# A new planned order for all engines of a cross-attention and expert kernel, and other hands for some copies

## The diff under test

Every entry of `TIMES` is another, so the order of steps may differ on every engine. `SPLIT_BY_DVE` has half 3 in place of half 0. `MOVED_BY_ACT` differs in 54 of 128 places and has 76 ones where it had 94. `RING`, the banks, the jobs' sequence (`JOBS`) and every instruction are as before.

```diff
-SPLIT_BY_DVE = (0, 2, 4, 6, 7)
+SPLIT_BY_DVE = (2, 3, 4, 6, 7)
...
-MOVED_BY_ACT = tuple(c == "1" for c in "11100101111110111111110110101001111011010101110101101111100101100111011101100111111111111111010101111011110101111100111111011111")
+MOVED_BY_ACT = tuple(c == "1" for c in "00100111010010000011110011111100101101000101011011110010111101010010011110101101011111111111111111000001100111100101110010010111")
...
-        "load_weight": (987, 1492, 2958, 3305, 10222, 10264),
-        "weight": (739, 1129, 2710, 2943, 5142, 5248, 13612, 13766),
-        "weight_lo": (853, 1243, 2824, 3056, 5268, 5361, 13737, 13942),
-        "load_context": (320,),
-        "load_rest": (400,),
...
+        "load_weight": (1300, 2166, 2709, 3955, 9623, 9668),
+        "weight": (860, 1213, 2231, 2999, 5112, 5207, 12702, 12797),
+        "weight_lo": (970, 1620, 2575, 3821, 5498, 5498, 12971, 13262),
+        "load_context": (1345,),
+        "load_rest": (1120,),
...
-        "turn": (4351, 4400, 4515, 4630, 4914, 4949, 5145, 5204, 5292, 5473, 5927, 5982, 6108, 6143, 6269, 6355, 6597,
...
+        "turn": (4467, 4490, 4595, 5089, 5112, 5228, 5262, 5354, 5391, 5465, 5564, 5598, 6480, 6514, 6630, 6664,
...
-        "pv": (6736, 6750, 7023, 7500, 8033, 8409, 8421, 9132, 9144, 9178, 10190, 10746, 11458, 11470, 11579, 12420,
...
+        "pv": (7036, 7082, 8005, 8072, 8118, 8934, 9174, 9241, 9633, 9679, 10790, 10836, 10903, 10970, 11016,
...
-        "out": (15120, 15215, 15306, 15514, 15629, 15743, 16003, 16147, 16320, 16551, 16677, 16780, 24070, 24167,
...
+        "out": (14038, 14129, 14238, 14433, 14542, 14697, 15177, 15268, 15384, 15612, 15850, 15994, 24005, 24164,
...
-        38502, 38845, 38915, 38983, 39051, 39120, 39190, 39258, 39331),
...
+        37342, 37410, 37478, 37546, 37614, 37685, 37753, 37821, 37889),
```

More of the change, by code:

```diff
@@ L60 @@
 LN_ORDER = tuple(range(NT))
-MOVED_BY_ACT = tuple(c == "1" for c in "11100101111110111111110110101001111011010101110101101111100101100111011101100111111111111111010101111011110101111100111111011111")
+MOVED_BY_ACT = tuple(c == "1" for c in "00100111010010000011110011111100101101000101011011110010111101010010011110101101011111111111111111000001100111100101110010010111")
 TIMES = {
-        "job": (409, 455, 933, 983, 1232, 1325, 1416, 1507, 1597, 1688, 1779, 1894, 1940, 2033, 2124, 2286, 2471,
[5 rows of a table removed]
[L70 to L75, removed]
-        "load_weight": (987, 1492, 2958, 3305, 10222, 10264),
-        "weight": (739, 1129, 2710, 2943, 5142, 5248, 13612, 13766),
-        "weight_lo": (853, 1243, 2824, 3056, 5268, 5361, 13737, 13942),
-        "load_context": (320,),
-        "load_rest": (400,),
[L81 to L87, removed]
[5 rows of a table removed]
-        "mask": (3955, 4080, 4130, 4180, 4441, 4507, 4572, 4638, 4861, 4927, 5063, 5128, 5390, 5529, 5600, 5744, 5988,
[8 rows of a table removed]
-        "exp": (4019, 4142, 4210, 4342, 4519, 4633, 4778, 4856, 4939, 5063, 5509, 5636, 5717, 5797, 5878, 5959, 6132,
[8 rows of a table removed]
-        "invert": (4230, 4426, 4745, 5047, 5194, 5727, 5888, 6144, 6397, 6678, 7259, 7583, 7796, 7985, 8382, 8596,
[4 rows of a table removed]
-        "norm": (4258, 4306, 4453, 4501, 4772, 4831, 5075, 5133, 5221, 5280, 5756, 5815, 5918, 5976, 6173, 6232, 6464,
[8 rows of a table removed]
-        "turn": (4351, 4400, 4515, 4630, 4914, 4949, 5145, 5204, 5292, 5473, 5927, 5982, 6108, 6143, 6269, 6355, 6597,
[8 rows of a table removed]
-        "move": (4432, 4470, 4598, 4703, 4992, 5017, 5212, 5417, 5463, 5590, 6039, 6086, 6202, 6213, 6388, 6504, 6853,
[8 rows of a table removed]
-        "load_stack": (11419, 12706, 14873, 16812),
[3 rows of a table removed]
-        "o_hi": (8161, 9334, 11726, 13459, 16903, 17860, 21043, 23922),
-        "o_lo": (8256, 9418, 11793, 13599, 16983, 17951, 21134, 23989),
-        "load_res": (14076, 22231),
-        "raw": (13603, 13643, 13683, 13723, 15302, 15528, 15835, 19041, 19198, 19568, 20416, 20545, 21119, 21248,
[4 rows of a table removed]
-        "split": (15008, 15071, 15132, 18826, 18986, 19353, 20201, 20264, 20851, 20914, 21938, 22163, 22701, 22764,
[4 rows of a table removed]
-        "split_lo": (15161, 15386, 15693, 18899, 19057, 19426, 20274, 20404, 20977, 21107, 22011, 22236, 22774, 23033,
[4 rows of a table removed]
-        "out": (15120, 15215, 15306, 15514, 15629, 15743, 16003, 16147, 16320, 16551, 16677, 16780, 24070, 24167,
-        24258, 24487, 24578, 24669, 24940, 25031, 25122, 25396, 25486, 25577),
-        "hidden": (18215, 18407, 18594, 18662, 18925, 19019, 19117, 19185, 19495, 19565, 19645, 19713, 20297, 20385,
[8 rows of a table removed]
-        "act_hi": (18763, 19289, 20098, 20977, 22001, 22587, 23293, 23999, 25769, 26406, 27300, 27885, 28434, 29047,
-        29534, 30083, 30633, 31182, 31732, 32282, 32831, 33444, 33930, 34480, 35030, 35579, 36129, 36678, 37228,
-        37778, 38327, 38877),
-        "act_lo": (18844, 19414, 20217, 21065, 22120, 22709, 23377, 24134, 25877, 26499, 27451, 28031, 28563, 29130,
-        29680, 30229, 30779, 31328, 31878, 32428, 32977, 33527, 34076, 34626, 35176, 35725, 36275, 36824, 37374,
-        37924, 38473, 39023),
-        "value": (19253, 19335, 19836, 19998, 20102, 20229, 20590, 20741, 20809, 21059, 21127, 21764, 21844, 22050,
[8 rows of a table removed]
-        "add": (19483, 19610, 19956, 20141, 20351, 20426, 20690, 20914, 20989, 21483, 21624, 21864, 21992, 22189,
[8 rows of a table removed]
-        "final": (30791, 30971, 31011, 31087, 39406, 39482, 39558, 39634),
-        "res_bias": (14722, 14853, 15031, 15516, 22904, 23211, 23340, 23470),
-        "out_evac": (15431, 15877, 16469, 16912, 24381, 24792, 25245, 25730),
[6 rows of a table removed]
-        "logits": (17906, 26923),
-        "logits_evac": (18213, 27229),
-        "logits_turn": (18321, 27338),
-        "logits_sum": (18360, 27440),
-        "router_exp": (18401, 27491),
-        "route": (18437, 18978, 19349, 27747, 28251, 28934),
@@ new lines @@
+        "job": (460, 504, 1040, 1084, 1314, 1408, 1503, 1597, 1691, 1785, 1880, 1972, 2049, 2143, 2237, 2332, 2496,
[5 rows of a table added]
+        "round": (537, 955, 1117, 1165, 1620, 1902, 1960, 2326, 2374, 2432, 2572, 2845, 2903, 2951, 3311, 3369,
+        3417, 3682, 3964, 4422, 4829, 5622, 7950, 8615, 8887, 9153, 9394, 9623, 10084, 10705, 13028, 13853),
+        "evac": (601, 1019, 1181, 1240, 2026, 2092, 2158, 2390, 2449, 2516, 2695, 2918, 2984, 3044, 3384, 3450,
+        3510, 3755, 4162, 4549, 4970, 5797, 5938, 6221, 6621, 7084, 7562, 8023, 8688, 8959, 9233, 9458, 9687,
@@ new lines @@
+        10169, 11004, 11474, 12016, 12508, 13100, 13932),
+        "store": (2106, 2211, 2530, 2998, 4243, 4630, 5050, 5877, 10249, 11085, 13181, 14013),
+        "load_weight": (1300, 2166, 2709, 3955, 9623, 9668),
[3 more added lines that the diff above has]
+        "load_rest": (1120,),
+        "load_tokens": (5632, 5677),
+        "ln_stats": (1350, 1451, 1552, 1653, 6086, 6315, 6983, 8105),
@@ new lines @@
+        "ln_rstd": (1465, 1566, 1921, 1975, 6201, 6532, 7531, 8340),
+        "ln_apply": (1754, 1800, 1980, 2218, 7348, 8260, 8306, 8515),
+        "sel": (2015,),
+        "sel_split": (4229,),
+        "score": (3951, 4205, 4522, 5155, 5508, 6557, 7161, 7572, 8151, 8670, 8991, 9416, 10139, 10715, 11049,
[5 rows of a table added]
+        "mask": (4026, 4060, 4094, 4128, 4297, 4344, 4392, 4440, 4616, 4663, 4711, 4758, 5247, 5295, 5342, 5390,
[8 rows of a table added]
+        "exp": (4077, 4126, 4176, 4225, 4362, 4480, 4540, 4600, 4680, 4887, 4947, 5008, 5562, 5680, 5740, 5801,
[8 rows of a table added]
@@ new lines @@
+        "invert": (4269, 4290, 4806, 4847, 4962, 5083, 5755, 5997, 6416, 6691, 7393, 7759, 7861, 8090, 8097, 8655,
[4 rows of a table added]
+        "norm": (4294, 4340, 4385, 4430, 4831, 4887, 4944, 5000, 5056, 5112, 5168, 5225, 5781, 5837, 6255, 6311,
[8 rows of a table added]
+        "turn": (4467, 4490, 4595, 5089, 5112, 5228, 5262, 5354, 5391, 5465, 5564, 5598, 6480, 6514, 6630, 6664,
[8 rows of a table added]
+        "move": (4515, 4813, 4813, 5138, 5172, 5302, 5339, 5413, 5450, 5525, 5624, 5671, 6540, 6574, 6746, 6888,
[8 rows of a table added]
+        "load_stack": (10703, 11980, 14118, 15644),
[3 rows of a table added]
@@ new lines @@
+        "o_hi": (8221, 10192, 11053, 13345, 16203, 18860, 20530, 23532),
+        "o_lo": (8594, 10661, 12848, 13518, 16286, 19919, 23117, 23688),
+        "load_res": (13396, 22517),
+        "raw": (12508, 13441, 14073, 15934, 16922, 17047, 17172, 17561, 18259, 18418, 19010, 19281, 19671, 19796,
[4 rows of a table added]
+        "split": (13985, 15384, 16859, 17361, 17608, 18217, 18809, 19019, 19470, 19522, 20241, 20961, 21012, 21382,
[4 rows of a table added]
+        "split_lo": (16788, 16913, 17038, 17427, 18125, 18284, 18876, 19147, 19537, 19662, 20307, 21069, 21362,
[4 rows of a table added]
@@ new lines @@
```

(20 more changed lines are left out.)

## What the kernel has to compute

```python
# per core: x, ctx (1024, 512), 16 heads of 32, fp32
q = layernorm(x) @ Wq + bq;  k = ctx @ Wk + bk;  v = ctx @ Wv + bv
scores = where(abs(key - query) <= 128, q @ k.T / sqrt(32), -1e9)      # per head
x = x + (softmax(scores) @ v) @ Wo + bo
h = layernorm(x)
sel_probs = sigmoid(h @ expert_sel.T)                                   # 16 experts
gates = top4(sel_probs) / sum(top4) * route_scale
x = x + sum over the 4 chosen experts of gate * (relu(h @ keys[e]) @ values[e])
```

## Where the time went without the edit

| | before |
|---|---|
| time, median of 3 runs | 408.13 us (406.53 to 408.49) |
| the profiled execution: its time, its span | 410.37 us, 408.3 us |
| span of the 8 cores | 403.1 to 408.3 us |
| TensorE (PE) busy | 389.8 us, 95% |
| VectorE (DVE) busy | 273.6 us, 67% |
| ScalarE (ACT) busy | 206.2 us, 50% |
| GpSimd (POOL) busy | 182.1 us, 45% |
| mean granted TensorE clock | 0.987 on the slowest core |

### Its profile

One profiled execution on the slowest core, in us unless ns is written; L12 is line 12 of the kernel. 1 busy time (PEld: TensorE's weight loads), 2 busy tenths in 40 slices (PEclk: granted clock), 3 DMA queues, 4 the chain that ended last, 5 costly groups with the idle time before them and its releaser, 6 DMA issues.

```text
span 408.3 us, 7050 instructions; the slowest of 8 cores (403.1 to 408.3 us)
## 1 busy us (share of the span) xinstructions
PE 389.8 (95%) x2238; PEld 298.4 (73%) x2238; DVE 273.6 (67%) x706; ACT 206.2 (50%) x505; POOL 182.1 (45%) x229
## 2 busy tenths in 40 slices
PE   7999979999799998999999999999999999999996
PEld 5767757676566766776777777887888888888884
DVE  2744585766667776778886845586976655556665
ACT  3434695376778778677776744023233333332320
POOL 2402174342343546954456576232554445445530
PEclk9998999999899999999999999999999999999999
DMA  8963324000139855934113151112333633333302
GB/s 207 234 166 118 128 100 136 1 2 2 35 121 196 199 154 166 249 93 84 51 28 98 33 180 53 51 35 70 108 100 94 191 103 104 104 97 86 101 0 103
DMA packets 38451, 42.69 MB, mean 105 GB/s; under 512 B 3328, under 2 KB 23808, under 8 KB 38416
## 3 DMA queue, kind: packets, MB, share of 16 engines
q1 hardware_dynamic: 37552, 40.68, 35.9%
q10 hardware_dynamic: 864, 1.57, 1.0%
HBM read 34.90 MB, written 6.82 MB: 102 GB/s over the span
## 4 chain that ended last, share of the span: by engine, by line
PE 82%; DMA 5%; SPq 3%; DVE 2%; ACT 2%; issue 2%; POOL 1%; DVEq 0%; ACTq 0%; POOLq 0%
PE bank L1143 22%; PE bank L1168 21%; PE bank L1066 9%; PE bank L1009 7%; PE bank L1018 6%; PE bank L1105 6%; PE bank L1086 5%; DMA raw_weight<-L_xattn_Wq_dram 3%; PE bank L1050 3%; PE bank L1031 2%; DMA x<-x_dram 2%; SPq L540 1%; PE bank L1123 1%; SPq L551 1%; SPq L572 1%
## 5 line engine op out<-in xcount | busy, mean ns | idle before, releaser
L947 DVE SCALAR_TENSOR_TENSOR x<-bank,gates,x 128x512 f32<-128x512 f32 x128 | 90.8, 745 | 52.1 <-PE bank L1168 51.5
L669 POOL TENSOR_SCALAR probs<-probs,row_inv 128x384 f32<-128x384 f32 (+1 forms) x128 | 71.4, 571 | 84.4 <-DVE row_inv L860 84.1
L732 ACT ACTIVATE probs<-neg_scores,neg_max 128x384 f32<-128x384 f32 (+1 forms) x128 | 75.0, 591 | 10.3 <-DVE neg_max L851 10.3
L851 DVE CUSTOM_DVE_ANT_0 neg_scores<-bank,window 128x384 f32<-128x384 f32 (+1 forms) x128 | 63.8, 516 | 12.0 <-PE bank L1050 7.7
L687 POOL TENSOR_TENSOR values_lo<-raw_expert,values_hi 128x512 fp32r<-128x512 f32 x32 | 41.3, 1290 | 45.0 <-ACT values_hi L770 45.0
L1066 PE MATMUL bank<-ident,probs 128*128 128x128 f32 x352 | 55.7, 281 | 3.6 <-POOL probs L669 2.6
L687 POOL TENSOR_TENSOR keys_lo<-raw_expert,keys_hi 128x512 fp32r<-128x512 f32 x32 | 41.4, 1293 | 39.1 <-ACT keys_hi L770 39.1
L514 ACT COPY probs_t<-bank 128x384 f32<-128x384 f32 (+1 forms) x94 | 40.4, 455 | 36.3 <-PE bank L1066 34.0
L1066 PEld LDWEIGHTS bank<-ident,probs 128*128 128x128 f32 x352 | 41.6, 143 | 18.8 <-issue 11.2
L778 ACT ACTIVATE active_hi<-bank 128x512 fp32r<-128x512 f32 x32 | 19.1, 598 | 64.1 <-PE bank L1143 44.0
L1168 PE MATMUL bank<-values_hi,active_hi 128*128 128x512 f32 x128 | 51.2, 400 | 0.1
(11 more groups left out here) (122 smaller groups left out, 657.9 us busy)
## 6 DMA issues: line engine op xcount, KB each, us to landing
raw_expert<-L_ffn_keys_dram SPq DMA_DIRECT2D x32, 256.0 KB, 2.9
raw_expert<-L_ffn_values_dram SPq DMA_DIRECT2D x32, 256.0 KB, 2.7
stack_k<-k_scratch SPq DMA_DIRECT2D x12, 320.0 KB, 7.3
stack_q<-q_scratch SPq DMA_DIRECT2D x12, 256.0 KB, 4.8
c_in<-ctx_dram SPq DMA_DIRECT2D x4, 512.0 KB, 8.6
x_in<-x_dram SPq DMA_DIRECT2D x4, 512.0 KB, 8.5
k_scratch<-k_stage SPq DMA_DIRECT2D x4, 512.0 KB, 3.2
q_scratch<-q_stage SPq DMA_DIRECT2D x4, 512.0 KB, 7.6
```

What stands on the lines that cost most here:

```text
L669: pool.tensor_scalar(p, p, row_inv[:, u % RING:u % RING + 1], 1.0, ALU.mult, ALU.mult).then_inc(normed, 1)
L732: act.activation(probs[:, u % RING, lo:hi], neg_scores[:, u % NSM, lo:hi], ACT.Exp, bias=neg_max[:, u % RING:u % RING + 1], scale=-1.0, ac ...
L851: dve.tensor_tensor_reduce(out=neg_scores[:, u % NSM, lo:hi], in0=bank[score_ring(u)][:, lo:hi], in1=window[:, lo:hi], scale=-SCALE, scala ...
L947: dve.scalar_tensor_tensor(out=x2[blk][:, t, :], in0=bank[value_ring(n * TB + t)][:], scalar=gates[:, blk, t, e:e + 1], in1=x2[blk][:, t, ...
```

## On the chip

Faster: a run takes 4.4% less time than it did.

The changed kernel takes 389.78 us (median of 4 runs, 389.20 to 390.22) against 408.16 us, a ratio of 0.956 with a 95% interval of 0.953 to 0.959: 18.4 us faster. In the profiled executions the slowest core went from 408.3 to 388.2 us. The kernel before also had one core some 3 us behind the others, so the medians of the cores are the better pair: 404.6 and 387.4 us, 17.2 us apart.

A forecast was written before the change was run, and what follows sets the result against it. TensorE was taken to bound the kernel where the change acts. From 408.1 us, 7.5 us of gains (2.0 + 3.0 + 2.5) were subtracted and 3.0 us for new gaps added, giving 403.6 us; predicted 403.5 us, range 396 to 410.

The forecast's parts named there:

- TensorE bounds the kernel, and from 200 us on nothing can be won: Where the change acts: TensorE busy almost all the time; from 200 us no gap, twelve expert matmuls taking 2.72 us each time.
- Idle time of 11.5 us between 20 and 200 us and a low clock are all that can be won, and 7.5 us of it will be: Before about 200 us: only TensorE gaps and low clock winnable; 2.0 us start, 3.0 us at 100 us, 2.5 us rest.
- the 2.0 us that I named as one of the two worst: TensorE's idle between 20 and 200 us: 2.0 and 3.4 us of it said to lie in the two worst stretches.
- the clock: In the two worst stretches between 20 and 200 us: granted clocks of 0.91 cost about 1.8 us each.
- The start gives 2.0 us: At the kernel's start: 2.0 us of the 7.5 us gain counted.
- The wait for the Wq load: TensorE's single 2.0 us wait for wq_lo, behind a Wq load of 14.06 us that earlier issue could bring forward.
- 3.0 us of new gaps, as a table of fixed order has them somewhere: Somewhere in the new order: 3.0 us lost to gaps, GpSimd's longer time over weight 0 and VectorE's 18 extra copies.
- The table promises 14.4 us, and I don't take that at its word: At the table's last value: begins 14.4 us earlier; not believed, as the old table had been early at the first output matmul.
- the old drift: At the first output matmul: old table planned 151.2 us, the trace has it at 161.87 us.
- shorter planned transposes: In the new table: much of its promised figure comes from transposes planned shorter, which change no work.
- The strongest way to the slower side: TensorE waits for masks and copies, and the time is 415 us: Transposes and context work nearer producers: 1.8 us clock loss in each of two stretches, 6 us more gaps; slower chance 0.18.

## Looking back

### Why the prediction was wrong

The main cause of the measured 18.4 us is the new order of the steps as a whole, above all ahead of the first output matmul. With the new table alone, and the copies and weights divided as before, the kernel took 394.7 us, 13.9 us under before. The new division of the copies alone took 409.4 us, which is nothing. On top of the new table it and the new hands for the weights are worth about 2 us: with the table alone the cores with a clock of 0.996 to 1.000 took 389.2 us, and the cores of the changed kernel 387.1 us. The rest of the 4.9 us between the two times is a lower clock on cores 0 to 3 of that run. The matmuls of TensorE are the same 2238 in every one of these runs. What shrank is the time between their starts. Counted between the same matmuls by the median of the 8 cores, and without work that was only moved, about 14 of 17.0 us were won ahead of the first output matmul, 1 us from there to the first expert matmul, and 1.5 us behind that.

Point by point:

- *TensorE bounds the kernel, and from 200 us on nothing can be won.* TensorE did bound it, and the expert matmuls kept their 2.72 us for twelve. The second half came close: behind the first expert matmul (188 us in the kernel before) only about 1.5 us were won. With the new order only for what it plans ahead of the first output matmul the kernel took 396.4 us, 6.6 us more than with all of it; but on the median core 4.4 us of that were missing when the first output matmul began, mostly since 3 us of work came ahead of it again.
- *Idle time of 11.5 us between 20 and 200 us and a low clock are all that can be won, and 7.5 us of it will be.* This is the step that failed, by size: with the 3.0 us set against it, 4.5 us of net gain were forecast, and 18.4 us were measured. It failed twice. First, the visible idle time went almost whole: from 20 to 200 us it fell from 11.5 to 0.9 us on the slowest core. (The stretch from 40 to 60 us, with 2.3 us, had more of it than the 2.0 us that I named as one of the two worst.) Second, I read the busy share of the matmuls as if it were work. A 512-column matmul is recorded as 390 ns busy while its successor can start 227 ns after it, so up to 163 ns of waiting at each step vanish inside "busy". Between the slowest cores, 11.1 of the 20.1 us came out of busy time. The stretch from 120 to 140 us, before and after, shows it (busy us and instructions of PE, PEld, DVE, ACT and POOL, then clock and DMA):

```profile
120.00:140.00 20.00, 20.00 (x162) 13.90 (x161) 14.45 (x53) 14.77 (x44) 9.56 (x18) 1.00 0.76 176
120.00:140.00 20.00, 20.00 (x146) 16.05 (x145) 17.45 (x54) 15.75 (x43) 10.35 (x18) 1.00 0.69 172
```

TensorE is busy for 20.0 of 20 us in both, and its weight loads for 13.9 and 16.1 us; in the expert stretch they are busy for 16.6 in every 20 us. The mix of matmuls differs between such stretches, so this is a hint and not a measure. About 3 us of a median core are the clock (mean 0.991 to 0.999 of 404.6 us), which I had sized well enough.

- *The start gives 2.0 us.* On a typical core it gave nothing: the first v projection starts at 57.3 us before and 57.1 us after. The wait for the Wq load and its slow clock did go, but the first k projections came later (12.7 and 13.0 us) and the lag was filled up by 57 us. Only the slowest core of before, which was late from the start, gained some 3 us there.
- *3.0 us of new gaps, as a table of fixed order has them somewhere.* They weren't there. The idle of TensorE ahead of the first output matmul is down to the start-up and waits of 0.6 us and less.
- *The table promises 14.4 us, and I don't take that at its word.* This was the second failure. The old table was 7 us too early at the first output matmul (planned 151.2 us, median 158.2 us); the new one is true to 0.6 us (planned 140.4 us, median 141.0 us), and on core 0 the planned begins of norms, transposes, copies and masks of block 0 agree with the trace to 0.3 us in the median (1.1 us at most), where the old ones are 4 to 5.3 us too early by the end of it. I took the old drift as a reason to distrust the new figure, and put that figure down to shorter planned transposes. They are planned at 0.34 instead of 0.35 us for three. What changed is that the old table leaves 0.12 us for a pv step and 0.51 us for a group of row scores, and the new one 0.56 and 0.73 us, where the traces have 0.55 to 0.57 and 0.73 us. A change that gives a plan the durations of the trace is a change of just that drift. The measured shift at the end is 17.0 us. Behind the first output matmul the distrust was in place: there the table promises another 3.6 us (from 10.8 to 14.4), none of which came, and at the last value step the new plan is 4.0 us too early (the old one 6.6 us).
- *The strongest way to the slower side: TensorE waits for masks and copies, and the time is 415 us.* It didn't happen with the planned order, but it is what a small disturbance of it does. With only the probability transposes put forward, the kernel took 408.9 us; with the copies put forward too, 419.0 us.

How does the order do it? The traces show two things. First, TensorE's queue no longer reaches a step before its input. The two x transposes on one bank stood side by side and cost 1.8 and 1.1 us, the first v projection 1.6 us for the low weights. Put back into the new order, these places cost 9.7 us (399.5 us), more than twice their own 3.9 us of waiting: VectorE alone stood idle for 3.4 us, as its queue had the copies of two transposes first that now came later, and TensorE then waited 2.2 us for what VectorE did behind them. Second, the other engines are further ahead when TensorE comes: on core 0 after 100 us, 48 units instead of 40 had been scored and masked, and VectorE had been busy for 51.3 instead of 41.4 us between 40 and 100 us:

```profile
40.00:100.00 60.00, 55.30 (x411) 39.16 (x409) 41.36 (x138) 40.18 (x114) 24.91 (x41) 0.97 0.19 63
```

is the kernel before (PE, PEld, DVE, ACT, POOL, then clock and DMA), and the kernel after is

```profile
40.00:100.00 60.00, 59.26 (x466) 43.98 (x465) 51.28 (x174) 43.24 (x127) 27.56 (x48) 1.00 0.25 88
```

The two can't be had apart. Taking the three waits of that kind out of the old order by moving five steps gave nothing (410.9 us), as 2.5 us of waits for masks came in their place, and giving the old order the new one's longer time between norm and transpose cost 10.5 us (417.9 us). With only the probability transposes put forward in the new order, their waits for the copies that free their banks cost 19.1 us. Shown is that the gain belongs to the whole order. That the durations in the plan made it good is argued from the drift and from the 0.12 us for pv steps that take 0.57 us, and not shown, since no plan with other durations was made. Which property of the old order was at fault stays open.

### What to carry to other kernels

Size what an engine with pipelined instructions can still give back from the pitch of their starts, or from the weight loads' busy time beside a stretch that is known to be dense, and not from the idle time. Where every engine runs a fixed order, compare the plan's begins with the trace first: the old plan drifted by 7 us at the first output matmul, and nearly all of that came back on top of what the new plan promised there. Hold the durations in a plan against the trace, kind by kind: a new plan deserves to be believed as far as they match. Don't mend such an order by moving one kind of step; five steps of TensorE moved cost 9.7 us, and one kind moved cost 19 us, so plan all queues again. And before a difference between two runs is put down to the edit, compare cores with the same granted clock: here more than half of 4.9 us was the clock.

### What the runs showed of the hardware that was not expected

An idle stretch of 1.6 us on TensorE was followed by the low clock. On core 0 of the kernel before, 1.58 us of idle for the low part of Wv is followed by these matmuls (start, us, what):

```profile
57.43 0.63 PE L1018 MATMUL bank<-wv_hi,c_t_lo 128*128 128x512 f32 x1
57.86 0.63 PE L1018 MATMUL bank<-wv_hi,c_t_hi 128*128 128x512 f32 x1
...
60.00 0.39 PE L1018 MATMUL bank<-wv_hi,c_t_hi 128*128 128x512 f32 x1
60.22 0.39 PE L1018 MATMUL bank<-wv_lo,c_t_hi 128*128 128x512 f32 x1
```

Starts are 0.43 us apart there and 0.22 us afterwards, and the granted clock from 53 to 60 us is 0.76. These are the two levels, 1.2 and 2.4 GHz. This agrees with the Trainium skill, page "TensorE: Matmul & The Clock Gate", section "What's actually happening", which knows these two states and calls the slow one the default. It wasn't the rule, though: with the probability transposes put forward, TensorE had about 17 us of gaps before them and the granted clock stayed at 0.998 to 1.000 on every core. Those gaps are 0.3 us on average (52 of them), and they cost their full length without the clock's help.

The clock can also be lower with no idle time at all, on one half of the cores. With the new table and the old division of copies, core 0 was busy for every microsecond from 320 to 380 us at a granted clock of 0.95, with 0.81 to 0.94 in five of its twelve stretches of 5 us and 1.00 in the others; 64 of its expert matmuls started about 260 ns apart instead of 227 ns. Core 4 did the same work at 1.00. What ran differently on the two halves, no run here shows.
